# A recommendation tower on one core: feature rows fetched row by row by SyncE for six tiles and by ScalarE for three

**Profiler page.** How to read it: one execution, slowest core, us unless ns; L and a number is a source line. 1 busy time by engine, 2 the same in 40 slices (tenths; PEclk the granted TensorE clock), 3 DMA queues, 4 the chain that set the end, 5 groups by cost and what they waited for, 6 DMA issues and landing times.

```text
span 543.8 us, 16318 instructions
## 1 busy us (share of the span) xinstructions
PE 501.3 (92%) x6384; PEld 407.5 (75%) x6384; DVE 252.3 (46%) x491; ACT 120.0 (22%) x214; POOL 394.1 (72%) x420
## 2 busy tenths in 40 slices
PE   0699999999999999999999999998999999999886
PEld 0477888878777787877877788787877778777674
DVE  2785735453352544335453452635335254433433
ACT  4983302112120111211112121211212011121211
POOL 6777777777777777777777777777777777777720
PEclk9989999999999999999999999999999999999999
DMA  8785122122221222222222222212122221222200
GB/s 281 253 260 178 51 55 57 54 57 55 55 53 53 54 55 57 55 57 53 53 57 56 56 54 54 54 53 59 54 58 55 55 52 53 55 54 55 54 25 2
DMA packets 17662, 38.89 MB, mean 72 GB/s; under 512 B 7650, under 2 KB 8675, under 8 KB 17587
## 3 DMA queue, kind: packets, MB, share of 16 engines
q0 software_dynamic: 13216, 27.09, 18.7%
q1 hardware_dynamic: 4370, 10.78, 6.0%
HBM read 37.83 MB, written 0.01 MB: 70 GB/s over the span
## 4 chain that ended last, share of the span: by engine, by line
POOL 53%; PE 24%; issue 18%; DMA 3%; DVE 1%; ACT 0%; POOLq 0%; DVEq 0%
POOL rows L332 53%; PE acc L606 6%; PE acc L610 5%; PE acc L607 5%; DMA rows<-table,ids_sb 3%; PE gram L676 2%; PE trans L602 2%; PE picks L626 1%; PE picks L625 1%; PE misc L714 0%; DVE prod L504 0%; PE misc L607 0%; PE misc L606 0%; PE misc L610 0%; DMA ids_sb<-ids 0%
## 5 line engine op out<-in xcount | busy, mean ns | idle before, releaser
L332 POOL DMA_INDIRECT rows<-table,ids_sb x413 | 393.3, 952 | 126.9 <-issue 122.8
L606 PE MATMUL acc<-w_hi,emb_hi 128*128 128x512 f32 x416 | 175.2, 421 | 0.2
L610 PE MATMUL acc<-w_hi,emb_lo 128*128 128x512 f32 x416 | 165.7, 398 | 0.0
L607 PE MATMUL acc<-w_lo,emb_hi 128*128 128x512 f32 x416 | 165.0, 397 | 0.0
L494 DVE TENSOR_TENSOR emb_lo<-trans,emb_hi 128x512 fp32r<-128x512 f32 (+1 forms) x112 | 73.0, 652 | 186.1 <-ACT emb_hi L375 186.1
L375 ACT CAST emb_hi<-trans 128x512 fp32r<-128x512 f32 (+1 forms) x112 | 62.4, 557 | 254.2 <-PE trans L602 203.3
L602 PE MATMUL trans<-ident,rows 128*128 128x128 f32 x413 | 66.9, 281 | 30.4 <-DMA rows<-table,ids_sb 29.9
L610 PEld LDWEIGHTS acc<-w_hi,emb_lo 128*128 128x128 f32 x416 | 78.7, 189 | 19.2
L606 PEld LDWEIGHTS acc<-w_hi,emb_hi 128*128 128x128 f32 x416 | 79.1, 190 | 15.4 <-DVE emb_lo L494 0.4
L607 PEld LDWEIGHTS acc<-w_lo,emb_hi 128*128 128x128 f32 x416 | 79.2, 190 | 14.3
L485 DVE COPY embT<-trans 128x512 f32<-128x512 f32 (+1 forms) x112 | 73.3, 654 | 20.9 <-PE trans L602 19.8
(11 more groups left out here) (63 smaller groups left out, 333.3 us busy)
## 6 DMA issues: line engine op xcount, KB each, us to landing
w_raw<-weights SPq DMA_DIRECT2D x16, 512.0 KB, 5.0
rows<-table,ids_sb POOLq DMA_INDIRECT x413, 2.5
side_rows<-table SPq DMA_DIRECT2D x384, 0.5 KB
pick_ids_sb<-pick_ids SPq DMA_DIRECT2D x1, 896.0 KB
table_raw<-table SPq DMA_DIRECT2D x1, 512.0 KB, 7.3
ids_sb<-ids SPq DMA_DIRECT2D x1, 195.0 KB, 2.6
pick_ids_sb<-pick_ids SPq DMA_DIRECT2D x1, 128.0 KB
b_sb<-b SPq DMA_DIRECT2D x1, 128.0 KB, 4.3
```

What stands on the lines that cost most here:

```text
L332: nc.gpsimd.indirect_dma_start(rows[:, f, :], None, tables[f], bass.IndirectOffsetOnAxis(ap=ids_sb[:, tile.t * GATHERS + f:tile.t * GATHER ...
L606: nc.tensor.matmul(into, hi, weight_hi, start=first, stop=False)
L607: nc.tensor.matmul(into, hi, weight_lo, start=False, stop=False)
L610: return nc.tensor.matmul(into, lo, weight_hi, start=False, stop=final)
```

**Old kernel.**

| what | value |
|---|---|
| three runs | 545.11, 545.14, 546.5 us |
| the profiled execution: its own time, its span | 545.62 us, 543.8 us |
| TensorE (PE) busy | 501.3 us, 92% of the span |
| GpSimd (POOL) busy | 394.1 us, 72% |
| VectorE (DVE), ScalarE (ACT) busy | 252.3 us, 120.0 us |
| chain that ended last | POOL 53%, PE 24%, issue 18%, DMA 3% |

**Task.**

```python
e = jnp.stack([tbl_0[ids[:, 0]], ..., tbl_26[ids[:, 26]]], axis=1)   # 2048 samples x 27 features x 128
inter = jnp.einsum('bfd,bgd->bfg', e, e)[:, TRIU_I, TRIU_J]          # 351 products per sample
h = jnp.concatenate([e.reshape(2048, -1), inter, dense_ctx], axis=1) # 3823 columns
h = jnp.maximum(h @ W_top1 + b_top1, 0.0)                            # 512
h = jnp.maximum(h @ W_top2 + b_top2, 0.0)                            # 256
y = h @ W_top3                                                       # 1
```

**Modification.** SyncE fetches the last gathered feature for six tiles (3, 5, 7, 9, 11, 13) and has two buffers for it, so that a fetch waits for the tile two places back in its list. ScalarE fetches the feature before it for tiles 6, 10 and 14: in each of the four tiles ahead of such a tile it loads eight row numbers and issues eight row DMAs behind its work on chunks 0, 1, 5 and 6. GpSimd gathers 407 times instead of 413. The row numbers are now loaded without `min_val` and `max_val`, and each list of numbers of a tile lies in a partition of its own.

```diff
@@ -54,9 +54,14 @@
 LATE = W_PAIRS - 2
 BURSTS = 2
 
-SIDE_TILES = [5, 9, 13]
-SIDE = GATHERS - 1
+SIDE_TILES = {GATHERS - 1: [3, 5, 7, 9, 11, 13], GATHERS - 2: [6, 10, 14]}
+BY_SYNC, BY_SCALAR = SIDE_TILES
+SIDE_BUFFERS = 2
 SIDE_IDS_AT_ONCE = 16
+
+FETCH_TILES = 4
+FETCH_CHUNKS = [0, 1, 5, 6]
+FETCH_ROWS = P // FETCH_TILES // len(FETCH_CHUNKS)
 TABLE_AFTER = [7]
 W_AHEAD = 4
 BLOCK32 = 32
@@ -124,7 +129,7 @@
 
 def gathers_of(t, q):
 
-    return [f for f in CHUNKS[q] if not (f == SIDE and t in SIDE_TILES)]
+    return [f for f in CHUNKS[q] if t not in SIDE_TILES.get(f, [])]
 
 
 def gathers_until(t, q):
@@ -174,8 +179,8 @@
             table_lo.append(nc.alloc_sbuf_tensor_at(f"table_lo{k}", [P, ROW_BLOCKS, DIM], F32R, offset=at))
         row_number = sb("row_number", [P, ROW_BLOCKS])
         pick_ids_sb = [sb(f"pick_ids_sb{k}", [P, TILES // 2, PAIR], I32) for k in range(len(PICKED))]
-        side_ids_sb = sb("side_ids_sb", [1, len(SIDE_TILES) * P], I32)
-        side_rows = sb("side_rows", [P, DIM])
+        side_ids_sb = {f: sb(f"side_ids_sb{f}", [len(tiles), P], I32) for f, tiles in SIDE_TILES.items()}
+        side_rows = {f: [sb(f"side_rows{f}_{b}", [P, DIM]) for b in range(SIDE_BUFFERS)] for f in SIDE_TILES}
         hot = [sb(f"hot{b}", [P, HOT_BLOCKS, PAIR], F32R) for b in range(2)]
         pick_hi = sb("pick_hi", [P, len(PICKED) * PAIR], F32R)
         pick_lo = sb("pick_lo", [P, len(PICKED) * PAIR], F32R)
...
@@ -285,22 +290,23 @@
             sp.dma_start(dense_sb[:, :], dense[:, :]).then_inc(dense_loaded, 16)
 
             def fetch_side_rows(i):
-                if i >= 1:
-
-                    sp.wait_ge(transposed, tile_of(SIDE_TILES[i - 1]).chunks(NQ - 1))
+                f = BY_SYNC
+                if i >= SIDE_BUFFERS:
+
+                    sp.wait_ge(transposed, tile_of(SIDE_TILES[f][i - SIDE_BUFFERS]).chunks(NQ - 1))
                 for at in range(0, P, SIDE_IDS_AT_ONCE):
-                    numbers = side_ids_sb[0:1, i * P + at:i * P + at + SIDE_IDS_AT_ONCE]
                     loads, found = nc.values_load_multi_w_load_instructions(
-                        numbers, engines=[mybir.EngineType.SP], min_val=0, max_val=tables[SIDE].shape[0] - 1)
+                        side_ids_sb[f][i:i + 1, at:at + SIDE_IDS_AT_ONCE], engines=[mybir.EngineType.SP])
                     for p, row in enumerate(found):
-                        sp.dma_start(side_rows[at + p:at + p + 1, :], tables[SIDE][bass.ds(row, 1), :]
-                                     ).then_inc(side_loaded[i], 16)
+                        sp.dma_start(side_rows[f][i % SIDE_BUFFERS][at + p:at + p + 1, :],
+                                     tables[f][bass.ds(row, 1), :]).then_inc(side_loaded[f][i], 16)
 
             for k in range(len(PICKED)):
                 load_pick_ids(1, TILES // 2, k)
-            sp.dma_start(side_ids_sb[:, :], side_ids[:, :]).then_inc(side_ids_loaded, 16)
-            sp.wait_ge(side_ids_loaded, 16)
-            for i in range(len(SIDE_TILES)):
+            for f in SIDE_TILES:
+                sp.dma_start(side_ids_sb[f][:, :], side_ids[f][:, :]).then_inc(side_ids_loaded, 16)
+            sp.wait_ge(side_ids_loaded, 16 * len(SIDE_TILES))
+            for i in range(len(SIDE_TILES[BY_SYNC])):
                 fetch_side_rows(i)
 
             sp.wait_ge(y_ready, TILES)
@@ -393,6 +399,25 @@
 
                 act.wait_ge(acc_ready, prev.t + 1)
                 nc.scalar.copy(second_hi[:, :], misc[:, :]).then_inc(h1T_hi_ready, 1)
+
+            def fetch_rows(n, q):
+
+                f = BY_SCALAR
+                first = SIDE_TILES[f][0] - FETCH_TILES
+                i, part = divmod(n - first, FETCH_TILES)
+                if n < first or i >= len(SIDE_TILES[f]) or q not in FETCH_CHUNKS:
+                    return
+                at = (part * len(FETCH_CHUNKS) + FETCH_CHUNKS.index(q)) * FETCH_ROWS
+                if at == 0:
+                    act.wait_ge(side_ids_loaded, 16 * len(SIDE_TILES))
+                if at == 0 and i >= SIDE_BUFFERS:
+
+                    act.wait_ge(transposed, tile_of(SIDE_TILES[f][i - SIDE_BUFFERS]).chunks(NQ - 1))
+                loads, found = nc.values_load_multi_w_load_instructions(
+                    side_ids_sb[f][i:i + 1, at:at + FETCH_ROWS], engines=[mybir.EngineType.Activation])
+                for p, row in enumerate(found):
+                    act.dma_start(side_rows[f][i % SIDE_BUFFERS][at + p:at + p + 1, :],
+                                  tables[f][bass.ds(row, 1), :]).then_inc(side_loaded[f][i], 16)
 
             def step(tile, prev, n):
 
@@ -407,6 +432,7 @@
                         embedding_hi(tile, q, n)
                         if picks_taken_after(tile, q):
                             pick_halves_hi(tile.pair)
+                        fetch_rows(n, q)
                     if n == 0:
                         for j in weights_after(q):
                             split_weights(j)
@@ -590,15 +616,17 @@
 
             def transpose_rows(tile, q, n):
                 pe.wait_ge(gathered[q], 16 * gathers_until(tile.t, q))
-                fetched = q == NQ - 1 and tile.t in SIDE_TILES
-                if fetched:
-                    pe.wait_ge(side_loaded[SIDE_TILES.index(tile.t)], 16 * P)
+                fetched = [f for f in CHUNKS[q] if f not in gathers_of(tile.t, q)]
+                for f in fetched:
+                    pe.wait_ge(side_loaded[f][SIDE_TILES[f].index(tile.t)], 16 * P)
                 if n >= 1 or q >= 2:
 
                     pe.wait_ge(lo_ready, tile.chunks(q) - 2)
                     pe.wait_ge(raw_ready, tile.chunks(q) - 2)
                 for a, f in enumerate(CHUNKS[q]):
-                    of = side_rows[:, :] if fetched and f == SIDE else rows[:, f, :]
+                    of = rows[:, f, :]
+                    if f in fetched:
+                        of = side_rows[f][SIDE_TILES[f].index(tile.t) % SIDE_BUFFERS][:, :]
                     last = nc.tensor.transpose(trans[tile.bank(q)][:, a * P:(a + 1) * P], of, ident[:, :])
                 last.then_inc(transposed, 1)
```

More of the change, by code:

```diff
@@ L214, in build @@
         side_ids_loaded = sem("side_ids_loaded")
-        side_loaded = [sem(f"side_loaded{i}") for i in range(len(SIDE_TILES))]
+        side_loaded = {f: [sem(f"side_loaded{f}_{t}") for t in tiles] for f, tiles in SIDE_TILES.items()}
         pick_ids_loaded = [sem(f"pick_ids_loaded{k}") for k in range(len(PICKED))]
@@ L804 @@
         "pick_ids": ids[:, PICKED].reshape(TILES // 2, PAIR, len(PICKED)).transpose(2, 0, 1),
-        "side_ids": ids[:, GATHERED[SIDE]].reshape(TILES, P)[SIDE_TILES].reshape(1, -1),
+        **{f"side_ids{f}": ids[:, GATHERED[f]].reshape(TILES, P)[tiles] for f, tiles in SIDE_TILES.items()},
         "dense": np.asarray(inputs["dense_ctx"]).reshape(TILES, P, DENSE).transpose(1, 0, 2).reshape(P, -1),
@@ L820 @@
     out = nc.dram_tensor("out", (P, TILES), F32, kind="ExternalOutput").ap()
-    build(nc, ap["ids"], ap["pick_ids"], ap["side_ids"], ap["dense"], [ap[f"table{f}"] for f in GATHERED],
+    build(nc, ap["ids"], ap["pick_ids"], {f: ap[f"side_ids{f}"] for f in SIDE_TILES}, ap["dense"], [ap[f"table{f}"] for f in GATHERED],
           [ap[f"table{f}"] for f in PICKED], ap["weights"],
```

**Outcome.** The kernel now needs 3.2% more time.

The changed kernel took 563.29 us (560.78 to 565.1, four runs) against 545.82 us (545.11 to 546.82, four runs) for the kernel before. The ratio is 1.0315, with a 95% interval from 1.0269 to 1.0362. The forecast was 549 us, 537 to 554.

What follows compares the result with a forecast made beforehand. The prediction took GpSimd and TensorE to bound the kernel together. New TensorE waits of 17.7 us, less some 14 us of vanishing old waits, took 545.1 us to 549 us, with 80% between 537 and 554 us.

Steps and rivals of the forecast that it cites:

- GpSimd and TensorE bound the kernel together, and six gathers fewer are worth 7.5 us: On GpSimd, six gathers of 1.25 us each are removed; TensorE could use all 7.5 us.
- SyncE keeps up: On SyncE, 65 us per tile without bounds; six tiles end near 437 us, before the last is needed at 461.
- ScalarE's fetch behind chunk 1 of even tiles delays the cast that TensorE waits for; elsewhere it fits: Between `pick_hi` and `second_hi`, a 4.6 us fetch makes TensorE wait 2.9 us in six even tiles, 17.7 us in all.
- The sum: 17.7 us of new waits, less 14 us of old ones: On TensorE, 545.1 + 17.7 - 14 = 549 us, as GpSimd gets ahead during the new waits.
- The way to the other side: ScalarE issues faster or its queue runs under the casts; the fetch hides before `second_hi` is needed, giving 538 us.

**Why the prediction was wrong.**

The direction was right and the size wrong: 3 to 4 us slower were forecast as the likeliest case, and 17.5 us were measured. The main cause is one place: eight row DMAs that ScalarE issues between two casts in six of the 16 tiles (2, 4, 6, 8, 10 and 12), ahead of the cast `second_hi` that TensorE needs. With that one fetch moved, 19.7 us were gone.

**GpSimd and TensorE bound the kernel together, and six gathers fewer are worth 7.5 us.** Right. With the 407 gathers and no row fetched the kernel took 537.8 us, 8.1 us less than before, with GpSimd holding 52% of the chain. With SyncE fetching its six tiles and ScalarE none, three gathers fewer, it took 542.7 us.

**SyncE keeps up.** Right. It was given 65 us for a tile and an end near 437 us, worked out by leaving the register operations of the bounds out of the 12.1 us that 16 rows had taken. The trace after has 62 us for a tile, and the last row issued at 431.2 us.

**ScalarE's fetch behind chunk 1 of even tiles delays the cast that TensorE waits for; elsewhere it fits.** Right in place and number, and this is the main cause of the slowdown; the length was put too high. Six waits of 2.9 us at the matmul were forecast, 17.7 us in all (6 x 2.95). There are six, of 2.2 to 2.7 us at the matmuls, 14.5 us in all; counted at the weight load ahead, they are 2.7 to 3.1 us each. A fetch takes 3.9 us (register load 0.73 us, then rows 0.4 us apart), not 4.6, and it starts with the cast `pick_hi` and not behind it. The wait shrinks less than that, since TensorE came sooner: in tile 4 it was ready 2.1 us after the start of `pick_hi` (160.87 and 158.73), where it had been 2.5 us in tile 8 before (283.75 and 281.25). With only this fetch moved from behind chunk 1 to behind chunk 4, all rows and gathers unchanged, the kernel took 543.55 us: 19.7 of 563.3 us hang on that place. The Trainium skill, in "DMA: Bandwidth & Descriptors", section "Issuing engines are not separate DMA queues", says that starting DMAs from several engines only saves the issuing sequencer's time, "which is usually small relative to the DMA itself". Here that time is the cost: eight rows of 0.5 KB hold ScalarE's queue for 3.9 us.

**The sum: 17.7 us of new waits, less 14 us of old ones.** This is the step that failed. The second term rested on a misreading: TensorE's 17.7 us of idle time between 34 and 518 us were called nearly all waits for rows, but only 11.8 us of waits for rows stand at its matmuls. They gave back 11.4 us (11.8 to 0.4), not 14. Both terms were some 3 us too high, so their difference, 3.1 us, came near the forecast 3.7 by luck. What made the forecast miss is two terms that it put at nothing without a reason.

- *The clock.* The prediction priced a wait at its length. Behind four of the six waits TensorE's granted clock was half, and its passes started 0.43 us apart instead of 0.23. With the waits filled with matmuls of zeros the clock stayed at full between 34 and 540 us and the kernel took 559.4 us, 3.9 us less; the four stretches of 3.4 us could cost 6.8 us at most. The Trainium skill, in "TensorE: Matmul & The Clock Gate", Part 1, has the same two levels, 1.2 GHz when TensorE has idled and 2.4 GHz when it is busy; the trace agrees (0.51 and 1.00 of full clock).
- *The products.* The prediction took TensorE's own work as unchanged. The bursts of short matmuls (128 products of pairs) went from 51.3 us in all to 60.4 us, with two queues now fetching rows beside them: 2.09 us for a burst with both queues, 1.77 and 1.80 us with one of them, 1.56 us with none.

With them the account is 14.5 (waits) + 3.9 to 6.8 (clock) + 9.1 (products) - 11.4 (old waits) = 16.1 to 19.0 us, and 17.5 us were measured. The terms lie in part beside each other, so it is a check and no exact division. The times alone give another account: 8.1 us less for six gathers fewer with no row fetched (537.8 us), 5.7 us more for fetching the rows on both queues with the one place moved (543.6 us), and 19.7 us more for the fetch behind chunk 1, of which 3.9 us go when the waits are filled. In the second step the bursts are 13.8 us longer in all (46.9 and 60.7 us) and TensorE's waits for rows 6.9 us shorter (6.9 and none), so the longer bursts are enough to explain it; what makes them longer stays open.

**The way to the other side** was that the fetch hides under the casts and 538 us come out. The fetch does start with the cast ahead of it, and it costs 3.9 us instead of 4.6, but TensorE stands ready at 160.9 us in tile 4 and `second_hi` ends at 163.2 us.

**What to carry to other kernels.**

Work handed to an engine with 22% busy time is not free: it has to fit in the gap between two of its instructions at the very place where it stands, in each kind of tile, and the gap is read from the timeline as the time until another engine needs the next result. Where TensorE is near its limit, price a new wait of 2 to 3 us at more than its length, for the clock behind it, and look at what becomes of its short matmuls when more rows are fetched one by one. Such a fetch paid on an engine with nothing else to do: SyncE's six tiles alone gave 3.1 us. Adding ScalarE's three tiles, even in a real gap, gave nothing more (2.2 us for both together).

**What the runs showed of the hardware that was not expected.**

- TensorE's granted clock fell to half behind waits of 2.2 to 2.7 us at its matmuls, but only behind four of six that were nearly alike (2.41 us near 94 us was followed by a fall, 2.38 us near 301 us was not). With ScalarE's rows alone it was three of six, and not the same ones. Behind the wait that ended at 233.1 us, TensorE worked for 1.5 us at full clock before the clock fell.
- Rows of 0.5 KB fetched one by one lengthen bursts of short matmuls, a little more with both queues than the two alone would add: 1.56 us without rows, 1.77 with SyncE, 1.80 with ScalarE, 2.09 with both (0.21 + 0.24 = 0.45 us would give 2.01). Most of it lies in single stops of over 0.1 us between two products: 41 in 24 bursts without rows, 68 with both queues. TensorE's idle time in them is put down to issue. The 512-column matmuls don't show it: 398 ns before and after in the pass with `emb_lo`.
- The bounds on loaded row numbers cost SyncE 4.0 of 12.1 us for 16 rows; without them a tile of 128 rows took 62 us instead of 96.
- A register load of row numbers took 1.2 us on SyncE (16 numbers) and 0.73 us on ScalarE (8 numbers).
